# A rebuilt end of the last batch, and gathers that stand one expert earlier in GpSimd's order

### What is the reference?

```python
xn = _layernorm(x, axis=-1)
s = _L0_attn_ref(xn, Wqkv_w, Wqkv_b, out_w, out_b)      # softmax(q k / sqrt(32)) v, then @ out_w.T + out_b
g = _silu(_L0_ffn_ref(xn, ...))
x = x + s * g

# inside _L0_ffn_ref: C = ceil(1.25 * T / E) = 160 slots for each expert
Xp = x[slots_token].reshape(E, C, d)
G = jnp.einsum('ecd,edi->eci', Xp, W_gate)
U = jnp.einsum('ecd,edi->eci', Xp, W_up)
Y = jnp.einsum('eci,eid->ecd', jax.nn.silu(G) * U, W_down)
Yf = Y.reshape(EC, d) * slots_w[:, None]
out = jnp.zeros((T, d), x.dtype).at[slots_token].add(Yf)
shared = jax.nn.silu(x @ shared_gate.T) * (x @ shared_up.T) @ shared_down.T
return (out + shared).reshape(b, s, d)
```

### What does the change do?

In GpSimd's order a gather now stands one expert earlier: four gathers are issued ahead of the loop, and `gather(e + 4)` stands where `gather(e + 3)` stood. There are still three buffers. In the last batch, the output products of the first three quarters of the context are issued in steps 2 to 7 of the last group, into four full banks of PSUM (`mx` and `aux`), and only the last quarter is multiplied behind the last step. The gate's Silu comes behind the last context instead of ahead of it; bias, gate, residual and store go by full tiles of 512 columns, with one store of 256 KB for each of the four.

```diff
@@ -793,12 +793,12 @@
         rows_stored(pool)
         pool.dma_start(slots[:], table.rearrange("(e s) c -> e (s c)", e=E)).then_inc(slots_loaded, 16)
         pool.wait_ge(tokens_done, 1)
-        for e in range(NX):
+        for e in range(NX + 1):
             gather(e)
         sums_stored(pool)
         for e in range(E):
-            if e + NX < E:
-                gather(e + NX)
+            if e + NX + 1 < E:
+                gather(e + NX + 1)
             if e == W_FROM + 2 * KT + 6:
                 ahead.gpsimd(pool, 0)
             scatter(e)
@@ -1035,11 +1035,15 @@
     att_done = sem("c_att_done")
     y_done = sem("c_y_done")
     y_stored = sem("c_y_stored")
+    last_done = sem("c_last_done")
+    last_gated = sem("c_last_gated")
 
     x_v = x.rearrange("(b t p) d -> b p t d", p=P, t=TT)
     acc_v, acc2_v = (rows[0:T, :].rearrange("(b t p) d -> b p t d", p=P, t=TT) for rows in acc_rows)
     out_v = out.rearrange("(b t p) d -> b p t d", p=P, t=TT)
 
+    last_out = [mx[:, 0, :], mx[:, 1, :], aux[0][:], aux[1][:]]
+
     def rows(h, part):
 
         part = 2 - part if h % 2 else part
@@ -1049,8 +1053,11 @@
 
 
     BANK = {"x0": 0, "max1": 0, "x1": 1, "x2": 0, "q": 1, "max0": 1, "k": 0, "x3": 1}
-    TAIL = tuple(f"t{n}" for n in range(2 * TT))
-    BANK.update({use: (n + 1) % 2 for n, use in enumerate(TAIL)})
+    TAIL = ("t0", "t1")
+    BANK.update({"t0": 1, "t1": 0})
+
+    LAST_OUT = {2: ((0, (0, 1)),), 3: ((1, (0, 1)),), 4: ((2, (0, 1)),), 5: ((3, (0, 1)),),
+                6: ((0, (2,)), (1, (2,))), 7: ((2, (2,)), (3, (2,)))}
     PROLOGUE = (0, 1, 0, 1, 0, 1, 0, 1, 0, 1)
     SLOT_OF_X = {0: 0, 1: 1, 2: 2, 7: 3}
 
@@ -1266,9 +1273,10 @@
         over_groups(sp, step)
         for tt in (2, 3):
             load_x(B - 1, tt)
-        sp.wait_ge(y_done, TT * B)
-        sp.dma_start(out_v[B - 1], gate[:]).then_inc(y_stored, 16)
-        sp.wait_ge(y_stored, 16 * B)
+        for tt in range(TT):
+            sp.wait_ge(y_done, TT * (B - 1) + tt + 1)
+            sp.dma_start(out_v[B - 1, :, tt], gate[:, tt, :]).then_inc(y_stored, 16)
+        sp.wait_ge(y_stored, 16 * (B - 1 + TT))
         sp.wait_ge(x_turned, 32 * B)
 
     def scalar(act):
@@ -1369,11 +1377,11 @@
                     ctx_high(g - 1, (j - 1) % G)
 
         over_groups(act, step)
-        open_gate(B - 1)
         head_out(UNITS - 2, G * B - 1, 1, 2)
         head_out(UNITS - 1, G * B - 1, 1, 3)
         invert(G * B - 1, 1)
         ctx_high(G * B - 1, G - 1)
+        open_gate(B - 1)
 
     def vector(dve):
         def high_probs(unit, pair):
@@ -1483,9 +1491,13 @@
         head_out(UNITS - 1, G * B - 1, 3)
         normalise(G * B - 1, 1)
         ctx_low_part(G * B - 1, G - 1)
-        for use in TAIL:
-            tt, half = divmod(int(use[1:]), 2)
-            output(B - 1, half, tt, BANK[use], made(B - 1, G - 1, use))
+        for tt, at in enumerate(last_out):
+            dve.wait_ge(last_done, tt + 1)
+            dve.tensor_tensor(at, at, o_bias[:], ALU.add).then_inc(att_done, 1)
+            if tt == 0:
+                dve.wait_ge(gate_done, B)
+            dve.wait_ge(att_done, 2 * TT * (B - 1) + tt + 1)
+            dve.tensor_tensor(gate[:, tt, :], at, gate[:, tt, :], ALU.mult).then_inc(last_gated, 1)
 
     def gpsimd(pool):
         def low_probs(unit, pair):
@@ -1493,8 +1505,7 @@
             pool.tensor_tensor(p_lo[pair][:], probs[pair][:], p_hi[pair][:].bitcast(F32), ALU.subtract
                                ).then_inc(plo_done, 1)
 
-        def result(b, tt, bank, read):
-            pool.wait_ge(aux_read[bank], read)
+        def result(b, tt):
             pool.wait_ge(xin_loaded[tt % 2], 16 * (2 * b + tt // 2 + 1))
             pool.tensor_tensor(gate[:, tt, :], gate[:, tt, :], xin[tt % 2][:], ALU.add).then_inc(y_done, 1)
 
@@ -1508,12 +1519,13 @@
                     pool.dma_start(gate[:], acc2_v[b], accum_op=ALU.add).then_inc(acc_added, 16)
                 if s in (1, 3) and j in (1, 2) and has(b, 1, "x0"):
                     use = f"x{s - 1}"
-                    result(b - 1, product(j, s - 1)[3], BANK[use], turn(b, j, use) + 1)
+                    pool.wait_ge(aux_read[BANK[use]], turn(b, j, use) + 1)
+                    result(b - 1, product(j, s - 1)[3])
 
         over_groups(pool, step)
         for tt in range(TT):
-            use = TAIL[2 * tt + 1]
-            result(B - 1, tt, BANK[use], turn(B - 1, G - 1, use) + 1)
+            pool.wait_ge(last_gated, tt + 1)
+            result(B - 1, tt)
 
     def tensor(pe):
         def turn_maxima(g, pair, bank, free):
@@ -1582,6 +1594,12 @@
         v_product(pe, 1, 0, 1, 4)
         pe.wait_ge(ones_set, 4)
         yp_read(pe)
+
+        def last_product(tt, c):
+            for q, (cp, w) in enumerate(((ctx_hi, w_hi), (ctx_lo, w_hi), (ctx_hi, w_lo))):
+                last = pe.matmul(last_out[tt], cp[:, c, tt * P:(tt + 1) * P], w[:, c, 3 * D:4 * D],
+                                 start=(c == 0 and q == 0), stop=(c == G - 1 and q == 2))
+            return last
 
         def step(b, j):
             g = G * b + j
@@ -1616,15 +1634,27 @@
                         if s == 3 and j == 2:
                             pe.wait_ge(x_turned, 32 * (b + 1))
                         turned_product(pe, a, (j + 2) % G, BANK[use], turn(b, j, use), s - 2 * a - 3)
+                if not follows(b, j, 1):
+                    for tt, parts in LAST_OUT.get(s, ()):
+                        if parts[0] == 0:
+                            pe.wait_ge(clo_done, G * b + 2)
+                            if tt < 2:
+                                pe.wait_ge(mx_read, 2 * GH * (g + 1))
+                            else:
+                                pe.wait_ge(aux_read[tt - 2], turn(b, j, TAIL[3 - tt]))
+                        else:
+                            pe.wait_ge(clo_done, G * b + 3)
+                        for c in parts:
+                            last_product(tt, c)
                 if s == 5 and has(b, j, "max0"):
                     turn_maxima(g + 1, 0, BANK["max0"], turn(b, j, "max0"))
 
         over_groups(pe, step)
         for pair in range(NP):
             weigh_values(UNITS - 1, G - 1, GH - 1, pair)
-        for use in TAIL:
-            tt, half = divmod(int(use[1:]), 2)
-            out_product(B - 1, half, tt, BANK[use], turn(B - 1, G - 1, use))
+        pe.wait_ge(clo_done, G * B)
+        for tt in range(TT):
+            last_product(tt, G - 1).then_inc(last_done, 1)
 
     return Programs(sync, gpsimd, scalar, vector, tensor), Programs(None, ahead_gpsimd, ahead_scalar, ahead_vector, ahead_tensor)
```

### What did one profiled run look like?

How to read it: one execution, slowest core, us unless ns; L and a number is a source line. 1 busy time by engine, 2 the same in 40 slices (tenths; PEclk the granted TensorE clock), 3 DMA queues, 4 the chain that set the end, 5 groups by cost and what they waited for, 6 DMA issues and landing times.

```text
span 1566.0 us, 23435 instructions
## 1 busy us (share of the span) xinstructions
PE 1460.6 (93%) x7572; PEld 1168.3 (75%) x7572; DVE 1028.1 (66%) x1682; ACT 936.5 (60%) x1281; POOL 974.3 (62%) x590
## 2 busy tenths in 40 slices
PE   3999999989989999999999999999999999999975
PEld 2777877768778888766877777777778778777744
DVE  6766666612333222378888878788788887788782
ACT  3433434323444444367877877877778778778773
POOL 1444444463545655277777778688687787777783
PEclk9999999989999999999999999999999999999987
DMA  8345444617999998434636436356337246264442
GB/s 286 112 167 165 166 170 175 254 58 249 296 291 268 244 265 204 78 73 113 131 65 179 92 98 160 70 135 145 71 108 171 51 139 137 58 176 92 89 137 56
DMA packets 106318, 234.61 MB, mean 150 GB/s; under 512 B 19584, under 2 KB 20608, under 8 KB 101904
## 3 DMA queue, kind: packets, MB, share of 16 engines
q1 hardware_dynamic: 87296, 203.29, 44.7%
q0 software_dynamic: 18960, 30.52, 10.5%
HBM read 120.98 MB, written 61.97 MB: 117 GB/s over the span
## 4 chain that ended last, share of the span: by engine, by line
PE 68%; DVE 9%; DMA 7%; issue 7%; ACT 5%; POOL 3%; SPq 0%; POOLq 0%; DVEq 0%; ACTq 0%
PE pv L1555 11%; PE gu L617 11%; PE aux L1154 9%; PE mx L1533 6%; DMA xs<-xn_rows,tokens 6%; PE sc L1544 6%; PE aux L1164 5%; PE tp L647 5%; PE aux L1568 4%; PE yp L921 4%; DVE neg_max L1420 2%; ACT probs L1280 2%; POOL acc_rows L788 2%; DVE p_hi L1383 2%; PE gup L906 2%
## 5 line engine op out<-in xcount | busy, mean ns | idle before, releaser
L1493 POOL TENSOR_TENSOR p_lo<-probs,p_hi 128x1024 fp32r<-128x1024 f32 x256 | 619.4, 2420 | 215.5 <-DVE p_hi L1383 136.9
L1280 ACT ACTIVATE probs<-sc 128x1024 f32<-128x1024 f32 x256 | 262.0, 1024 | 112.2 <-PE sc L1544 107.8
L1420 DVE TENSOR_REDUCE neg_max<-mx 128x2 f32<-128x1024 f32 x256 | 311.1, 1215 | 11.3 <-PE mx L1533 9.4
L1555 PE MATMUL pv<-p_hi,v_cols 128*96 128x512 f32 x512 | 206.1, 403 | 6.8 <-POOL p_lo L1493 6.4
L1555 PE MATMUL pv<-p_lo,v_cols 128*96 128x512 f32 x512 | 204.4, 399 | 0.0
L1383 DVE CAST p_hi<-probs 128x1024 fp32r<-128x1024 f32 x144 | 130.5, 906 | 92.6 <-ACT probs L1280 85.8
L1533 PE MATMUL mx<-k_stack,q_stack 96*128 96x512 f32 x512 | 165.8, 405 | 15.7 <-DVE neg_max L1420 15.0
L1544 PE MATMUL sc<-q_stack,k_stack 98*128 98x512 f32 x512 | 167.9, 409 | 10.0 <-ACT probs L1280 7.7
L788 POOL DMA_INDIRECT acc_rows<-ys,tokens x64 | 93.8, 1466 | 128.0 <-ACT ys L852 108.3
L275 POOL DMA_INDIRECT slot_table<-entry,slot_no x128 | 127.5, 996 | 43.4 <-issue 43.4
L906 PEld LDWEIGHTS gup<-xt,raw_gu 128*128 128x128 f32 x1024 | 144.5, 198 | 5.7 <-issue 2.3
(11 more groups left out here) (180 smaller groups left out, 3104.1 us busy)
## 6 DMA issues: line engine op xcount, KB each, us to landing
raw_gu<-in_W_gate_dram SPq DMA_DIRECT2D x32, 512.0 KB, 4.6
raw_gu<-in_W_up_dram SPq DMA_DIRECT2D x32, 512.0 KB, 6.2
raw_dn<-in_W_down_dram SPq DMA_DIRECT2D x32, 512.0 KB, 8.3
q_stack<-q_hi SPq DMA_DIRECT2D x128, 128.0 KB, 3.2
k_stack<-k_hi SPq DMA_DIRECT2D x128, 128.0 KB, 3.1
xT_hi<-xT SPq DMA_DIRECT2D x9, 1024.0 KB, 5.0
xT_lo<-xT SPq DMA_DIRECT2D x9, 1024.0 KB, 8.9
xin<-in_x_dram SPq DMA_DIRECT2D x8, 1024.0 KB, 8.6
```

What stands on the lines that cost most here:

```text
L1280: act.activation(probs[pair][:], sc[:], ACT.Exp, scale=SCALE).then_inc(exp_done, 1)
L1420: dve.tensor_reduce(neg_max[h // 2][:, h % 2, 2 * tp:2 * tp + 2], mx[:], AX.X, ALU.max, negate=True).then_inc(mx_read, 1)
L1493: pool.tensor_tensor(p_lo[pair][:], probs[pair][:], p_hi[pair][:].bitcast(F32), ALU.subtract).then_inc(plo_done, 1)
L1555: last = pe.matmul(pv[h % 2][0:VW, :], v_cols[c // 2][:, 2 * pair + n, (c % 2) * 2 + h // 2, first:first + 3, :] .rearrange("p b d -> p (b ...
```

### What were the times without the change?

| | us |
|---|---|
| median of 3 runs (lowest, highest) | 1567.78 (1565.78, 1568.0) |
| the profiled execution, its own time | 1567.78 |
| its span in the trace | 1566.0 |
| TensorE matmul busy | 1460.6 (93%) |
| VectorE busy | 1028.1 (66%) |
| GpSimd busy | 974.3 (62%) |
| ScalarE busy | 936.5 (60%) |
| DMA `xs<-xn_rows,tokens` in the chain that ended last | 6% of the span |

### What did the forecast say?

The prediction took TensorE as the bound in the experts' stage, though also waiting for gathered rows. It took 15 us there and 8 us at the end off 1567.8 us, giving 1545 us, range 1538 to 1554.

### What happened to the run time?

The kernel now needs 2.6% less time.

The changed kernel takes 1525.63 us (median of 4 runs, 1524.22 to 1527.04); the kernel before took 1566.78 us beside it (4 runs, 1563.41 to 1568.0). The ratio is 0.9741, with a 95% interval of 0.9722 to 0.9759: about 41 us faster, where 1545 us had been forecast. The profiled execution took 1525.51 us, its span is 1523.8 us.

What follows compares the result with a forecast made beforehand.

Steps and rivals of the forecast that it cites:

- These waits should go: Experts' stage: gathers issued one expert earlier, over 8 us against 7.2 us to land, end TensorE's waits for gathered rows.
- Some 21 us can be had: Experts' stage: of TensorE's 25.1 us in 17 waits for rows, all but the first gather's 3.8 us can be gained.
- I count 15 of the 21 us: Experts' stage: gain counted as 15 us, since part of the wait should return as a wait for weights.
- I count 8 us: Kernel's end: 8 us gained from context 1.3 us sooner, a shorter output product and some 2 us less after the store starts.
- The last tiles of x take part of it back: Kernel's end: loads of x's last tiles wait for earlier results and reduce the end's gain; no separate size given.
- The strongest way to the other side: Experts' stage and last group: equal wait for weights replaces rows' wait, inserted products delay scores; about 1572 us, slower: 0.03.

### Why was the prediction wrong?

The direction and the places were right, the size was not: 23 us were counted, 41 us came.

**The main cause of the measured outcome** is the order of the gathers: with it alone the kernel took 1535.5 us, ratio 0.981 (0.978 to 0.984), of the 0.974 for the whole change. A gather that stands one expert earlier in GpSimd's order is issued a full expert (8 us) before it was, so that its 7 us to landing are over when TensorE comes to turn the rows. TensorE's stretch of experts went from 276.6 to 245.9 us, 8.01 us for each but the first two, with no wait for rows left but the first.

**"These waits should go":** right. In the kernel before, the two halves of one gather were issued at 389.9 and 391.2 us, the second landed 7.3 us later, and TensorE had waited for it 1.4 us; after the change the row of waits holds the stage's first gather and nothing else.

**"Some 21 us can be had":** this term was mis-sized, and it is the larger part of the miss. It took the idle time that the rows name for the cost of the waits. In the trace of before the 16 waits behind the first one sum to 18.7 us (the first was 6.4, not 3.8), but each time TensorE drained and filled again, about 0.28 us at 21 such places (TensorE's weight loads waited for rows there, its products in 16 of them), 5.9 us; and four times the granted clock stood at 1.2 GHz after a wait, where an expert's twelve `down` products took 3.9 to 4.35 us in place of 2.77, together 5.9 us. 18.7 + 5.9 + 5.9 = 30.5 us, against the 30.7 that the stretch lost. That a wait costs more than its idle time was put to the test: 15 waits made by hand, without any late transfer, were 17.1 us of idle time and cost 21.2 us. The part of the clock is read from the trace before alone; the waits made by hand did not lower it.

**"I count 15 of the 21 us":** this step, 6 us taken off for a wait for weights, failed outright. The DMA engines' busy share of 0.9 was taken for a limit, so that a faster TensorE would wait for weights instead. The same engines moved 330 GB/s from 370 to 470 us after the change, where they had moved 286 from 360 to 470 before, and no wait for weights came. The limit that was feared exists, but higher, and not by much: with 512 KB more copied for each expert the kernel took 9.6 us longer, the rate stood at 338 to 343 GB/s while the attention's weights were loaded, and TensorE waited 8.4 us for weights. The changed kernel itself moved 337 to 348 GB/s there from 380 to 450 us, so its margin was small. The Trainium skill, in "HBM Reference", section "Specifications (TRN2)", states that a core streaming alone measures about 425 GB/s, bounded by its 16 DMA engines. No run here shows that figure: with the copies, and indirect gathers and accumulating scatters among them, the engines moved 352 GB/s over the 120 us without a wait, 343 over the 50 us with waits, and 394 in the fastest 10 us of the stage. Those are the measurements to reckon with here.

**"I count 8 us" for the end:** 11.0 us came; alone the rebuilt end took 0.993 (0.992 to 0.995) of the time before. The context was ready 2.6 us sooner, not 1.3. Moving the gate's Silu accounts for as much as counted: from the end of the last product with the values to the end of the last part of the context it is 4.3 us now and was 5.6. Before, the first logarithm behind the last step started only at 1539.18 us, right behind that Silu and its table loads, though its products had been there since 1533.5. The other 1.2 us lie ahead of that and go in the main with the clock: its mean from the same point of the last group to the context was 0.97 (0.71 before), and the last four products with the values took 1.2 us in place of 2.0. That the products placed into the last steps are what held the clock up is argued from the two traces; it was not tried by itself. The output behind the context took 10.4 us in place of 16.6, 6.2 fewer where about 5 were counted (the 8 us less 1.3 for the Silu and 2 for the store); the store 2.4 in place of 4.6, as counted. The start of the store had been read off an "issue" piece of the chain at 1558.4 us; the store was issued at 1561.4.

**"The last tiles of x take part of it back":** right and small. GpSimd's last addition waited 0.56 us for its tile of x, and that load (3.08 us) is the last transfer in the chain.

**The strongest way to the other side** (the wait only changes its name, and the inserted products hold up the last steps; 1572 us) did not come about in either half.

### What carries over to other kernels?

An in-order queue that issues prefetches should have them in front of whatever waits for the consumer's own results; count the lead in periods of the consumer, and compare it with the median time to landing (here 6 to 7 us of lead against 7.2 us of landing, 8 us more after). To size such a gain, subtract the period of an iteration that does not wait from the period of one that does; the idle time in the rows leaves out the drain, the refill and what the clock loses. A high busy share of the DMA engines says little about room to spare (0.91 was 258 GB/s here, 1.05 was 330): ask for GB/s, and add known bytes to see where waits begin.

### What did the runs show of the hardware?

- The DMA engines' mean busy share is no measure of the rate they can reach: 0.91 went with 258 GB/s, 0.96 with 291, 1.05 with 330 and with 352. At the same share of 1.04 TensorE waited for weights in one stretch (343 GB/s) and not in another (338 GB/s, the 70 us before it).
- In the kernel before, the granted clock of TensorE fell to half behind waits of 1.95, 1.39, 1.70 and 3.00 us, but not behind one of 1.90 us between them, nor behind fifteen regular waits of 1.14 us made in the changed kernel. At half, 512-column products started 0.42 to 0.43 us apart; at full clock 0.23 us. The Trainium skill, in "TensorE: Matmul & The Clock Gate", section "Wait — 56ns, not 53.3ns?", gives 426.7 and 215.7 ns for 512 columns at the two levels. The trace agrees at 1.2 GHz; at 2.4 GHz it shows 0.23 us for these products.
